# A pre-norm attention and FP4 FFN block on one core: packed weight loads, one matrix for queries and keys, the second norm on ScalarE, a split last step and a new order

## The chip, the core and the metric

The kernel runs on one core of a Trainium2 chip. The metric is the time of one execution in microseconds (us), median of the runs. The engines are TensorE (PE: matmuls and transposes), VectorE (DVE), ScalarE (ACT), GpSimd (POOL) and SyncE (SP, which here only issues DMAs). Each engine takes its own instructions in the order in which they are written and waits on semaphores where the program says so.

## The reference

The input is 2048 rows of 128 floats.

```
xn = layernorm(x)
q, k, v = xn Wq^T + bq, xn Wk^T + bk, xn Wv^T + bv
qk = q k^T                                          # 2048 x 2048
theta = 0.5 + 0.2 sigmoid(qk) + 0.15 tanh(qk) + 0.1 relu(qk)
x2 = x + softmax(theta) v Wo^T + bo
xh = layernorm(x2)
gate, up = fp4(xh) fp4(w_gate)^T, fp4(xh) fp4(w_up)^T      # inner size 352
y = x2 + fp4(silu(gate) * up) fp4(w_down)^T
fp4: in blocks of 16, scale = max|.|/6, round to the grid 0, .5, 1, 1.5, 2, 3, 4, 6, times scale
```

## The kernel before

The 2048 rows are 16 tiles of 128. All of `x` is loaded in four DMAs and normalised first; `xnT` is its transpose. Weights are loaded one DMA each, and `Wk`, `Wq`, `Wo` are transposed on TensorE. Keys and queries are projections of `xnT`, kept as a high and a low fp16 part (`kT_hi`, `kT_lo`, `qT_hi`, `qT_lo`); four `projection("q", g)` give the queries of four tiles each. `Wo Wv` is one matrix, so `vo` holds the values already multiplied by `Wo`.

For a tile i the attention part is: `scores_half(i, h)` for two halves of 1024 keys (PE, three fp16 products each, into PSUM banks 0 to 3); `half_score_tanh`, `score_tanh` and `rectify` of each half (ACT); `tanh_sum` and `theta`, which also takes the row maximum (DVE); `below_maximum` (DVE); `transposes(i, g)` for four groups of 512 columns (PE, banks 4 and 5); `exponential(i, g)` (ACT, gives `probT`); `values(i, g)` (PE, bank 6); then `inverse_denominator` and `residual` (DVE). `scores_half(i + 1, h)` waits for `theta(i, h)`, since it overwrites its banks.

The FFN part runs some tiles behind, in steps numbered by `STEPS`: step n quantises the rows of tile n (128 columns) together with the hidden values of tile n - 2 (352 columns). A step is: `row_maxima`, `row_scales`, `row_inverses` (DVE), `scaled_rows` (POOL), `magnitudes` (ACT), `round_up`, `round_off` (DVE), `fp4_rows` (POOL), `ffn_transposes` (PE), `evacuate_ffn` (ACT). The rows come from `statistics2`, `aggregate2`, `variance_eps2` (DVE), `inverse_deviation` (POOL, a power on 128 x 1) and `normalize2` (DVE). Then `gate`, `up` (PE), `half_tanh` (ACT), `gate_tanh`, `times_up` (DVE), and after the step of the hidden values `down` (PE), `result` (DVE) and the store. The last steps hold less: step 15 the hidden values of tile 13, step 16 the rows of tile 15, step 17 the hidden values of tile 14, step 18 those of tile 15. Steps in `LATE` do `scaled_rows` and `fp4_rows` on DVE.

The order of all this on each engine is written out by hand, with one loop over j = 6 to 9 in the middle. `idle_products` are matmuls whose result nobody reads.

Of the kernel before, what the change touches and what calls it, by code (L numbers as in the profile page):

```python
# [5 lines left out]
def preln_attention_fp4_ffn_kernel(nc, x, Wq, bq, Wk, bk, Wv, bv, Wo, bo, w_gate, w_up, w_down, out):  # L6
# [3 lines left out]
    P = 128  # L10
    S, D = x.shape[1], x.shape[2]
    NT = S // P
    INNER = w_gate.shape[0]
# [13 lines left out]
    LATE = (NT, NT + 2)  # L27
    STEPS += [(None, NT - 3), (NT - 1, None), (None, NT - 2), (None, NT - 1)]

    NORM_ACT = (5, 7)  # L30
# [11 lines left out]
    with ctx:  # L42
# [8 lines left out]
        w_in = sb("w_in", [P, 4, D])  # L51
        bias_col = sb("bias_col", [P, 3])
        bv_cols = sb("bv_cols", [P, P])
# [11 lines left out]
        wT = sb("wT", [P, 3, D])  # L65
# [30 lines left out]
        rs2 = sb("rs2", [P, 1])  # L96

# [20 lines left out]
        s_xin = [sem(f"s_xin{c}") for c in range(4)]  # L118
        s_w = sem("s_w")
        s_bias = sem("s_bias")  # L120
# [15 lines left out]
        s_bvc = sem("s_bvc")  # L136
        s_bvo = sem("s_bvo")
        s_bo2 = sem("s_bo2")
# [3 lines left out]
        KINDS = ("x", "w", "k", "q", "wvo", "vo", "gate", "up", "down")  # L142
# [33 lines left out]
        s_rs = sem("s_rs")  # L176
        s_nm = sem("s_nm")
# [46 lines left out]

        def step_of_rows(i):
            return [r for r, h in STEPS].index(i)

        def step_of_hidden(i):
            return [h for r, h in STEPS].index(i)
# [20 lines left out]
        def quant_cols(n):  # L250
            return slice(0 if has_rows(n) else D, QC if has_hidden(n) else D)
# [32 lines left out]
        def _(pool):  # L284
# [3 lines left out]
                                    base=0, pattern=[[-1, P]], channel_multiplier=1).then_inc(s_ident, 1)  # L288
# [1375 lines left out]
```

## Time and profile before

| | us |
|---|---|
| median of 3 runs (206.84 to 207.06) | 207.05 |
| the profiled execution | 207.02 |
| its span, first to last instruction | 205.0 |
| PE busy | 196.7 |
| DVE busy | 188.8 |
| ACT busy | 162.7 |
| POOL busy | 68.6 |

Busy times are of the span. An instruction's duration includes its start and end, which overlap with its neighbours' on the same engine, so the step from one start to the next is up to a tenth of a us shorter. One f32 product shows as two records in a PE row (x8 is four products of `values`), a transpose as one.

### The profile page before, as it was taken

The page shows a single profiled execution, that of the slowest core. Times are in us where ns is not written, and L with a number is a line of the kernel's source. Part 1 is how long each engine was busy: PE and PEld are TensorE (multiplying, and loading weights), DVE is VectorE, ACT ScalarE, POOL GpSimd, SP SyncE. Part 2 cuts the span into 40 slices and gives each one's busy share as a digit, 9 for nine tenths or more (in the row PEclk, how much of TensorE's full clock was granted, in tenths as well). Part 3 has the DMA queues.
Part 4 walks back from the last instruction along what each step waited for, and adds up shares of the span by engine and source line. Part 5 has one row for each costly group of instructions (what it writes and reads, how often), then busy time and mean ns, then how long its engine had stood idle before and what let it go on. Part 6 is the DMA issues. An engine that isn't in the chain of part 4 may idle for free.

```text
span 205.0 us, 4039 instructions
## 1 busy us (share of the span) xinstructions
PE 196.7 (96%) x1370; PEld 159.1 (78%) x1370; DVE 188.8 (92%) x436; ACT 162.7 (79%) x244; POOL 68.6 (33%) x89
## 2 busy tenths in 40 slices
PE   7899989999999999999999999999999999999794
PEld 7845668687888887787878888878787879897683
DVE  0999999999999999999999999999999999989781
ACT  2179999999999998989898998889997898543220
POOL 1553555014273405050414112513231543244310
PEclk9999999999999999999999999999999999999999
DMA  5700000000000000000000000000000000000000
GB/s 144 220 11 2 3 0 0 5 0 0 3 0 0 2 3 0 0 17 1 14 0 16 2 0 16 13 0 16 0 13 3 3 0 16 0 13 26 23 18 26
DMA packets 4921, 3.21 MB, mean 16 GB/s; under 512 B 870, under 2 KB 4390, under 8 KB 4902
## 3 DMA queue, kind: packets, MB, share of 16 engines
q1 hardware_dynamic: 4326, 2.71, 4.6%
q10 hardware_dynamic: 576, 0.26, 0.5%
q8 instruction: 11, 0.18, 0.4%
q14 instruction: 8, 0.07, 0.1%
HBM read 1.92 MB, written 1.05 MB: 14 GB/s over the span
## 4 chain that ended last, share of the span: by engine, by line
PE 76%; DVE 14%; issue 3%; ACT 3%; DMA 2%; POOL 1%; DVEq 0%; ACTq 0%; POOLq 0%
PE ps L1363 25%; PE ps L1344 19%; PE ps L1351 13%; PE ps L1392 5%; PE ps L1374 4%; PE ps L1382 3%; PE ps L1402 3%; DMA x_sb<-in_L_attn_x_dram 2%; PE ps L1287 2%; DVE xn L747 1%; DVE ub L835 1%; DVE stats L729 1%; DVE qsc L899 1%; PE ps L1308 1%; ACT ps L479 1%
## 5 line engine op out<-in xcount | busy, mean ns | idle before, releaser
L1363 PE MATMUL ps<-vo,probT 128*128 128x129 f32 x512 | 67.7, 275 | 0.0
L1363 PEld LDWEIGHTS ps<-vo,probT 128*128 128x128 f32 x512 | 63.5, 192 | 4.0 <-issue 0.7
L485 ACT ACTIVATE probT<-ps 128x512 f32<-128x512 f32 x64 | 38.1, 609 | 7.8 <-PE ps L1351 7.3
L822 DVE SCALAR_TENSOR_TENSOR th<-th 128x1024 f32<-128x1024 f32 x32 | 39.0, 1217 | 0.1
L1351 PE MATMUL ps<-ident,ub 128*128 128x128 f32 x256 | 36.8, 273 | 0.3 <-ACT probT L485 0.3
L473 ACT ACTIVATE th<-ps 128x1024 f32<-128x1024 f32 x32 | 33.1, 1036 | 2.1 <-PE ps L1344 2.0
L336 POOL TENSOR_TENSOR qv<-qsrc,qsc 128x480 f32<-128x480 f32 (+2 forms) x17 | 16.4, 965 | 54.9 <-DVE qsc L913 54.9
L1351 PEld LDWEIGHTS ps<-ident,ub 128*128 128x128 f32 x256 | 30.0, 141 | 4.9 <-issue 0.5
L479 ACT ACTIVATE ps<-ps 128x1024 f32<-128x1024 f32 x32 | 33.6, 1050 | 0.0
L476 ACT ACTIVATE th<-ps 128x1024 f32<-128x1024 f32 x32 | 33.3, 1042 | 0.0
L331 POOL TENSOR_TENSOR rs<-ve,minus_half 128x1 f32<-128x1 f32 x16 | 14.0, 877 | 31.1 <-DVE ve L869 31.1
L344 POOL TENSOR_TENSOR qdst<-qv,qsc 128x480 f32<-128x480 f32 (+2 forms) x17 | 16.4, 967 | 22.7 <-DVE qv L924 22.7
L835 DVE CUSTOM_DVE_ANT_0 ub<-ps,th,rmax 128x1024 f32<-128x1024 f32 x16 | 20.4, 1278 | 0.2
L835 DVE CUSTOM_DVE_ANT_0 ub<-ps,th 128x1024 f32<-128x1024 f32 x16 | 19.4, 1213 | 0.4 <-ACT ps L479 0.2
L1344 PE MATMUL ps<-kT_hi,qT_hi 128*128 128x512 f16 x64 | 19.1, 379 | 0.7 <-DVE rmax L835 0.7
L842 DVE TENSOR_SCALAR ub<-ub,rmax 128x2048 f32<-128x2048 f32 x15 | 19.2, 1280 | 0.1
L1344 PE MATMUL ps<-kT_hi,qT_lo 128*128 128x512 f16 x64 | 19.0, 379 | 0.0
L1344 PE MATMUL ps<-kT_lo,qT_hi 128*128 128x512 f16 x64 | 19.0, 379 | 0.0
L1411 PE MATMUL ps<-ident 128*128 128x128 f32 x104 | 15.4, 309 | 1.5 <-POOL ident L287 1.5
L1411 PEld LDWEIGHTS ps<-ident 128*128 128x128 f32 x104 | 14.8, 224 | 1.9 <-POOL ident L287 1.5
L518 ACT COPY ffT<-ps 128x512 f32<-128x512 f32 (+2 forms) x19 | 10.1, 534 | 7.5 <-PE ps L1402 7.5
L508 ACT ACTIVATE qm<-qv 128x480 f32<-128x480 f32 (+2 forms) x19 | 10.3, 541 | 6.4 <-POOL qv L336 3.4
(96 smaller groups left out, 290.5 us busy)
## 6 DMA issues: line engine op xcount, KB each, us to landing
x_sb<-in_L_attn_x_dram SPq DMA_DIRECT2D x4, 256.0 KB, 4.9
out_dram<-xbo SPq DMA_DIRECT2D x16, 64.0 KB, 1.7
wgu_in<-in_L_ffn_w_gate_dram SPq DMA_DIRECT2D x1, 176.0 KB
wgu_in<-in_L_ffn_w_up_dram SPq DMA_DIRECT2D x1, 176.0 KB
wd_in<-in_L_ffn_w_down_dram SPq DMA_DIRECT2D x1, 176.0 KB, 5.8
w_in<-in_L_attn_Wk_dram ACTq DMA_DIRECT2D x1, 64.0 KB, 3.9
w_in<-in_L_attn_Wq_dram ACTq DMA_DIRECT2D x1, 64.0 KB, 4.7
w_in<-in_L_attn_Wo_dram ACTq DMA_DIRECT2D x1, 64.0 KB, 5.0
```

What stands on the lines that cost most here:

```text
L336: nc.gpsimd.tensor_tensor(blocks(qv[:, n % 2, c]), blocks(qsrc[:, n % 2, c]), over(scales_of(n)[:, 2, :]), ALU.mult).then_inc(s_v, 1)
L473: nc.scalar.activation(th1[:, i % 2, half(h)], scores[h], ACT.Tanh, scale=0.5)
L476: nc.scalar.activation(th2[:, i % 2, half(h)], scores[h], ACT.Tanh).then_inc(s_tanh[h], 1)
L479: nc.scalar.activation(scores[h], scores[h], ACT.Relu).then_inc(s_relu[h], 1)
L485: nc.scalar.activation(probT[:, i % 2, bank_cols(g)], ps[:, b, :], ACT.Exp, scale=0.1).then_inc(s_exp[g], 1)
L822: nc.vector.scalar_tensor_tensor(out=t, in0=th2[:, i % 2, half(h)], scalar=1.5, in1=t, op0=ALU.mult, op1=ALU.add).then_inc(s_sum[h], 1)
L835: nc.vector.tensor_tensor_reduce(out=ub[:, i % 2, half(h)], in0=scores[h], in1=th1[:, i % 2, half(h)], scale=1.0, scalar=start, op0=ALU.ad ...
L842: nc.vector.tensor_scalar(t, t, rmax[:, i % 2, 1:2], None, ALU.subtract).then_inc(s_below, 1)
L1344: ins = nc.tensor.matmul(scores[h][:, c], q[:, cols], k[:, kc], start=first, stop=last)
L1351: ins = nc.tensor.transpose(ps[:, b, (t % 4) * P:(t % 4 + 1) * P], ub[:, i % 2, t * P:(t + 1) * P], ident[:, :])
L1363: ins = nc.tensor.matmul(ps_pv, probT[:, i % 2, t * P:(t + 1) * P], vo[:, t, 0:VC], start=t == 0, stop=t == NT - 1)
L1411: nc.tensor.matmul(ps[:, b, 0:P], ident[:, :], ident[:, :], start=True, stop=True)
```

## The change

It rewrites the setup, moves the second norm, splits the last step and rearranges all engines' orders.

- Loads: `Wk`, `bk`, `Wq`, `bq` come as one array `w_kq` (128 x 258) and `Wv`, `bv`, `Wo^T` as `w_vo` (128 x 257), laid out on the host; gate and up weights as one array. `x` comes in five loads of 2, 2, 4, 4 and 4 tiles. There are 2 DMAs on ACT's queue where 4 were, and 8 on SP's ahead of the stores where 11 were.
- Queries: from each weight row ACT takes away the mean of row and bias (`weight_means`, `centred_weights`, six instructions), so that applied to xn - 1 the weight gives W xn + b. One product of the centred weights, `qkT`, makes keys whose queries are the rows xn - 1 themselves. `xnT` is evacuated with - 1 (groups 0 and 1 on ACT, 2 and 3 on DVE), and POOL makes `qT_hi` and `qT_lo` from it (`query_rows`, `query_remainders`). The three weight transposes, the four `projection("q")`, their evacuations and remainders, `value_bias` and `output_bias` are gone. Six of the eight pairs of tiles are normalised on ACT, where it was two.
- Second norm: `normalize2` is an ACTIVATE on ACT. POOL computes its bias in two instructions on 128 x 1 (`minus_mean`) behind the power.
- Last tile: its hidden values are two steps, 18 (columns 0 to 255) and 19 (256 to 351); `down(15)` is in two parts.
- Order: the loop's FFN work is at other places; in the end phase `down(9)` and `ffn_transposes(13)` stand ahead of `values(15, 3)`, `round_up(14)` ahead of `inverse_denominator(15)`. Idle products: 13 + 3 at the start where 19 were, none before `scores_half(1, 1)` where 7 were, 18 in the end phase where 26 were.

```diff
-    STEPS += [(None, NT - 3), (NT - 1, None), (None, NT - 2), (None, NT - 1)]
-    NORM_ACT = (5, 7)
+    STEPS += [(None, NT - 3), (NT - 1, None), (None, NT - 2), (None, NT - 1), (None, NT - 1)]
+    PARTS = {len(STEPS) - 2: (0, 2), len(STEPS) - 1: (2, 3)}
+    X_LOADS = ((0, 2), (2, 4), (4, 8), (8, 12), (12, 16))
+    ROWS_DVE = (2, 3)
+    NORM_ACT = (1, 3, 4, 5, 6, 7)
...
+            def query_rows(g):
+                pool.wait_ge(*rows_out(g))
+                nc.gpsimd.tensor_copy(qT_hi[:, bank_cols(g)], xnT[:, bank_cols(g)]).then_inc(s_qhi, 1)
+            def query_remainders(g):
+                pool.wait_ge(s_qhi, g + 1)
+                nc.gpsimd.tensor_tensor(qT_lo[:, bank_cols(g)], xnT[:, bank_cols(g)], qT_hi[:, bank_cols(g)],
+                                        ALU.subtract).then_inc(s_rest["q"], 1)
...
+            def minus_mean(i):
+                pool.wait_ge(s_rs, i + 1)
+                nc.gpsimd.tensor_tensor(shift2[:, 0:1], mv2[:, 0:1], rs2[:, :], ALU.mult).then_inc(s_shift, 1)
+                pool.wait_ge(s_shift, 2 * i + 1)
+                nc.gpsimd.tensor_tensor(shift2[:, 1:2], zero_col[:, :], shift2[:, 0:1],
+                                        ALU.subtract).then_inc(s_shift, 1)
...
             for j in range(6, 10):
                 fp4_rows(j - 4)
+                minus_mean(j - 3)
                 scaled_rows(j - 3)
                 inverse_deviation(j - 2)
...
+            def weight_means(kind):
+                act.wait_ge(s_wvo if kind == "v" else s_wkq, 16)
+                a = ("k", "q", "v").index(kind)
+                nc.scalar.activation(w_scaled[:, a, 0:D + 1], weight_and_bias(kind), ACT.Identity,
+                                     scale=-1.0 / D if kind == "v" else 1.0 / D,
+                                     accum_out=w_mean[:, a:a + 1]).then_inc(s_wmean[kind], 1)
...
+            def normalize2(i):
+                n = step_of_rows(i)
+                act.wait_ge(s_shift, 2 * i + 2)
+                wait(act, *scaled(last_rows(n)))
+                nc.scalar.activation(qsrc[:, n % 2, 0:D], xbo[:, i, :], ACT.Identity, bias=shift2[:, 1:2],
+                                     scale=rs2[:, :]).then_inc(s_nm, 1)
...
+                score_tanh(j, 0)
+                magnitudes(j - 4)
+                rectify(j, 0)
+                exponential(j - 1, 0, 4)
+                half_score_tanh(j, 1)
+                score_tanh(j, 1)
+                exponential(j - 1, 2, 4)
+                rectify(j, 1)
+                normalize2(j - 3)
                 evacuate_ffn(j - 4, 4)
...
-            projection("q", 2, 7)
...
-            projection("q", 3, 7)
```

How the start of ACT's program moves, first before (L424 are the weight loads, L441 the evacuation of the transposed weights, L430 of `xnT`, L447 of keys and queries, L436 the norm):

```order
L424 DMA w_in<-in_L0_attn_Wk_dram 128x128
L424 DMA w_in<-in_L0_attn_Wq_dram 128x128
L424 DMA w_in<-in_L0_attn_Wo_dram 128x128
L424 DMA w_in<-in_L0_attn_Wv_dram 128x128
L426 ACT_TABLE_LOAD
L426 ACTIVATE warm<-ident 128x1
L441 COPY wT<-ps 128x384
L430 COPY xnT<-ps 128x512
L447 ACTIVATE kT_hi<-ps,bias_col 128x512
L430 COPY xnT<-ps 128x512
L447 ACTIVATE qT_hi<-ps,bias_col 128x512
L436 ACTIVATE xn<-x_sb,nmr,rstd1 128x128 x2
```

And the same place of the changed kernel (L515 and L522 centre the weights, L534 evacuates their product, L529 is the norm, L506 the evacuation of `xnT`, L538 of the keys, L546 of the values, L563 the first tanh):

```order
L515 ACTIVATE w_scaled,w_mean<-w_kq_in 128x129 x2
L515 ACTIVATE w_scaled,w_mean<-w_vo_in 128x129
L522 ACTIVATE wc<-w_vo_in,w_mean 128x128
L522 ACTIVATE wc<-w_kq_in,w_mean 128x128 x2
L534 COPY qkT<-ps 128x128
L529 ACTIVATE xn<-x_sb,nmr,rstd1 128x128 x4
L506 ACTIVATE xnT<-ps,minus_one 128x512 x2
L529 ACTIVATE xn<-x_sb,nmr,rstd1 128x128 x2
L538 CAST kT_hi<-ps 128x512
L542 COPY wvoT<-ps 128x128
L538 CAST kT_hi<-ps 128x512
L529 ACTIVATE xn<-x_sb,nmr,rstd1 128x128 x6
```

ACT now handles the weights and twelve norms, and one evacuation of values (L546), ahead of the first tanh (L563).

DVE around the residual of the last tile, before (L856 is `residual(15)`, L851 its reciprocal, L943 `result`, L918 and L924 the rounding of step 14, L881 and L890 the hidden values of tile 13):

```order
L851 RECIPROCAL rden<-ps 128x1
L856 SCALAR_TENSOR_TENSOR xbo<-ps,rden,xbo 128x128
L861 BN_STATS st2<-xbo 128x6
L943 TENSOR_TENSOR xbo<-ps,xbo 128x128
L918 SCALAR_TENSOR_TENSOR qv<-qm,qv 128x480
L924 SCALAR_TENSOR_TENSOR qv<-qm,qv 128x480
L865 BN_AGGR mv2<-st2 128x2
L869 TENSOR_SCALAR ve2<-mv2 128x1
L943 TENSOR_TENSOR xbo<-ps,xbo 128x128
L881 SCALAR_TENSOR_TENSOR ga<-tg,ps 128x352
L890 SCALAR_TENSOR_TENSOR qsrc<-ga,ps 128x352
```

And in the changed kernel (L1021 and L1027 round, L959 and L964 are reciprocal and residual of tile 15, L983 and L993 the hidden values):

```order
L1046 TENSOR_TENSOR xbo<-ps,xbo 128x128
L1021 SCALAR_TENSOR_TENSOR qv<-qm,qv 128x480
L959 RECIPROCAL rden<-ps 128x1
L1027 SCALAR_TENSOR_TENSOR qv<-qm,qv 128x480
L964 SCALAR_TENSOR_TENSOR xbo<-ps,rden,xbo 128x128
L969 BN_STATS st2<-xbo 128x6
L983 SCALAR_TENSOR_TENSOR ga<-tg,ps 128x352
L975 BN_AGGR mv2<-st2 128x2
L979 TENSOR_SCALAR ve2<-mv2 128x1
L993 SCALAR_TENSOR_TENSOR qsrc<-ga,ps 128x352
```

One of two rounding instructions of step 14 now stands ahead of the last residual, and one `result` less stands between it and `ga`.

## Rows read from the trace of the kernel before

**Rows 1.** Windows: length, busy time of each engine, then granted clock

```profile
28.44:182.30 153.86, 153.55 (x1109) 125.55 (x1109) 150.16 (x314) 137.65 (x201) 49.11 (x58) 1.00 0.02 5
182.30:205.00 22.70, 18.24 (x125) 15.36 (x124) 15.85 (x46) 6.23 (x14) 5.65 (x7) 0.99 0.08 24
```

**Rows 2.** Windows of one tile's period: PE, PEld, DVE, ACT, POOL

```profile
93.93:104.14 10.21, 10.21 (x77) 8.40 (x75) 10.06 (x22) 9.13 (x14) 2.94 (x3) 1.00 0.03 7
```

**Rows 3.** The chain that ended last: start, us, what (records)

```profile
94.10 1.29 PE ps L1344 x6
95.39 0.59 PE ps L1374 x2
95.98 0.89 PE ps L1363 x8
...
98.76 0.87 PE ps L1351 x8
99.64 0.67 PE ps L1392 x6
...
183.34 0.44 PE ps L1402 x4
```

**Rows 4.** Waits: who waited for whom, us in total, times, longest

```profile
DVE stats L729 <- DMA x_sb<-in_L_attn_x_dram: 4.7, 1, 4.7
```

**Rows 5.** Timeline of ACT in the first 20 us: start, us, what

```profile
13.32 0.88 ACT L436 ACTIVATE xn<-x_sb,nmr,rstd 128x128 f32<-128x128 f32 x2 [0.15 <-DVE nmr L740]
...
16.15 0.56 ACT L456 COPY vo<-ps 128x512 f32<-128x512 f32 x1
...
18.29 1.02 ACT L473 ACTIVATE th<-ps 128x1024 f32<-128x1024 f32 x1 [0.43 <-PE ps L1344]
```

**Rows 6.** Timeline of PE, 28 to 48 us

```profile
28.44 0.60 PE L1344 MATMUL ps<-kT_hi,qT_hi 128*128 128x512 f16 x2 [0.67 <-DVE rmax L835]
...
45.20 0.59 PE L1344 MATMUL ps<-kT_hi,qT_lo 128*128 128x512 f16 x2
...
46.97 1.02 PE L1287 MATMUL ps<-xnT,wT 128*128 128x512 f32 x2
```

**Rows 7.** DMA issues: KB each, median us from issue to landing

```profile
out_dram<-xbo SPq DMA_DIRECT2D x16, 64.0 KB, 1.7
w_in<-in_L_attn_Wk_dram ACTq DMA_DIRECT2D x1, 64.0 KB, 3.9
w_in<-in_L_attn_Wv_dram ACTq DMA_DIRECT2D x1, 64.0 KB, 5.7
```

**Rows 8.** Groups by line: busy us, mean ns

```profile
L336 POOL TENSOR_TENSOR qv<-qsrc,qsc 128x480 f32<-128x480 f32 (+2 forms) x17 | 16.4, 965 | 54.9 <-DVE qsc L913 54.9
L876 DVE TENSOR_SCALAR qsrc<-xbo,mv,rs 128x128 f32<-128x128 f32 x16 | 5.6, 352 | 1.1 <-POOL rs L331 1.1
```

**Rows 9.** The power on POOL: duration in ns, min/median/max

```profile
L331 POOL TENSOR_TENSOR rs<-ve,minus_half x16: 548/892/1461, 42.6 to 186.4; 128x1 f32<-128x1 f32 x16
```

**Rows 10.** Timeline of PE at the start and at the last values

```profile
1.52 2.71 PE L1411 MATMUL ps<-ident 128*128 128x128 f32 x11 [1.52 <-POOL ident L287]
...
180.29 2.01 PE L1363 MATMUL ps<-vo,probT 128*128 128x129 f32 x16
```

**Rows 11.** Timeline of DVE behind the last values

```profile
182.54 0.35 DVE L856 SCALAR_TENSOR_TENSOR xbo<-ps,rden,xbo 128x128 f32<-128x128 f32 x1
...
190.68 0.52 DVE L924 SCALAR_TENSOR_TENSOR qv<-qm,qv 128x352 f32<-128x352 f32 x1
...
192.09 0.28 DVE L924 SCALAR_TENSOR_TENSOR qv<-qm,qv 128x128 f32<-128x128 f32 x1
...
192.70 0.23 DVE L938 TENSOR_TENSOR qdst<-qv,qsc 128x128 f32<-128x128 f32 x1
...
195.43 0.52 DVE L881 SCALAR_TENSOR_TENSOR ga<-tg,ps 128x352 f32<-128x352 f32 x1
...
202.63 0.29 DVE L943 TENSOR_TENSOR xbo<-ps,xbo 128x128 f32<-128x128 f32 x1 [2.07 <-PE ps L1392]
```

More of the change, by code:

```diff
@@ L721, in _ @@
             evacuate_ffn(17, 0)
+            magnitudes(19)
             evacuate_ffn(18, 0)
+            evacuate_ffn(19, 0)
         @block.vector
@@ L1510, in _ @@
                 if j >= 7:
                     down(j - 7)
-                transposes(j - 1, 2, 4)
-            values(8, 0)
-            transposes(8, 3, 5)
+                scores_half(j, 1)
+                transposes(j - 1, 0, 4)
+            values(7, 0)
+            up(4)
+            values(7, 1)
+            transposes(8, 2, 4)
+            values(7, 2)
+            scores_half(10, 0)
+            ffn_transposes(5, 4)
+            transposes(8, 1, 5)
+            values(7, 3)
+            gate(5)
@@ L1556, in _ @@
-            values(11, 0)
+            transposes(10, 0, 4)
+            up(6)
+            values(9, 3)
+            transposes(10, 2, 4)
+            transposes(10, 1, 5)
+            scores_half(12, 0)
+            ffn_transposes(7, 4)
+            values(10, 0)
+            gate(7)
+            values(10, 1)
+            transposes(10, 3, 5)
+            scores_half(12, 1)
+            values(10, 2)
+            transposes(11, 0, 4)
+            up(7)
+            values(10, 3)
+            scores_half(13, 0)
@@ L1557, in _ @@
+            transposes(11, 2, 4)
+            transposes(11, 1, 5)
+            values(11, 0)
+            ffn_transposes(8, 4)
+            down(4)
             transposes(11, 3, 5)
             values(11, 1)
[L1559 to L1569 removed]
+            scores_half(13, 1)
@@ L1570, in _ @@
+            values(11, 2)
+            gate(8)
+            values(11, 3)
+            up(8)
+            transposes(12, 0, 4)
+            down(5)
+            scores_half(14, 0)
+            down(6)
+            ffn_transposes(9, 4)
             values(12, 0)
             transposes(12, 2, 4)
+            transposes(12, 1, 5)
+            scores_half(14, 1)
+            gate(9)
             transposes(12, 3, 5)
             values(12, 1)
+            up(9)
+            values(12, 2)
             ffn_transposes(10, 4)
-            values(12, 2)
```

1001 lines of the change are left out of this document (498 added, 503 removed).

## The prediction

> **What bounds the kernel now.** I read the busy table first: PE is busy for 96% of the span, DVE for 92%, ACT for 79%. Then the windows: between the start of `scores_half(1, 1)` at 28.44 and the end of `values(15, 3)` at 182.30, PE is busy for 153.55 of 153.86 us [rows 1]. In one tile's period in the middle it is busy for all of 10.21 us, DVE for 10.06 and ACT for 9.13 [rows 2]. So PE bounds the middle, and DVE is right behind it.
>
> The chain's pieces say what a period is made of [rows 3]: two `scores_half` of 1.29, four `values` of 0.89, four `transposes` of 0.44 (half of the 0.87 for eight), `gate` and `up` of 0.59, `down` of 0.67, one `ffn_transposes` of 0.44. That is 2.58 + 3.56 + 1.76 + 1.18 + 0.67 + 0.44 = 10.19 against 10.21 measured: no gap to win there. Summed over the stretch of rows 1 (29 score halves, 64 `values`, 64 `transposes`, 26 `gate` and `up`, about 11.5 `ffn_transposes`, nine `down`, 1.0 of FFN weights, two query projections of 0.9) it is 151.5, so at most 2.4 us are scattered waits of tenths, though a busy row hides them.
>
> What is left is the two ends. The start is a string of latencies: x lands at 4.7 [rows 4], ACT makes its first tanh at 18.29 [rows 5], PE runs without gaps from 28.44 only [rows 6]. The end phase behind `values(15, 3)` takes 22.70 us [rows 1], of which PE's work is not the bound: there the chain of waits runs through DVE's quantisation for two dependent steps, rows of tile 15 and then its hidden values.
>
> **The start.** The changed kernel puts more on ACT ahead of the first tanh: six weight instructions, a copy of 0.25, twelve norms, two `xnT` and two key evacuations, one small copy and one evacuation of values. Two norms take 0.88, a start-to-start of 0.42 each; a 512-column evacuation takes 0.56 [rows 5]. The six centring instructions have a norm's shape, three of them with an accumulator that no row shows: at least 0.42 each, at most 0.6 (between a norm and a 512-column pass), I take 0.5, nearer the norm. Sum: 3.0 + 0.25 + 5.1 + 4 x 0.56 + 0.2 + 0.56 = 11.3 us. They can start when `w_kq` lands. The first 64 KB of weights took 3.9 us to land and the last, issued fourth, 5.7 [rows 7]; `w_kq` is twice 64 KB and issued first at 0.74, so it lands at 4.6 to 6.4, and I take 5.0, since the first x load beside it is half as long. If ACT then never waits, its first tanh starts at 16.3, 2.0 ahead of 18.29; with the late landing or POOL late, at 17.8. The first scores need more than ACT: the key remainders on DVE and the first `query_remainders` on POOL. I place the latter at about 15: POOL has the powers, one residual row, a copy and a subtraction to do, the last two near 1.0 each, since 480 columns take 0.97 [rows 8], and the scores behind it end by 16.4: just in time.
>
> Replaying the next 28 us in the new order with the durations of rows 2 to 6, I find ACT string-tight up to tile 1 and then PE again the bound. Not all of the 2.0 arrives: in the new order the second group of `transposes(0, ...)` uses the bank of the first and waits 1.7 us for its exponential, where the old order put FFN weights and `values` between. `scores_half(3, 1)`, which ends at 45.8 [rows 6], ends at 44.3: 1.5 earlier, of which 0.9 is `projection("q", 2)`. `projection("q", 3)`, the 1.02 row at 46.97 [rows 6] with 0.1 of it overlapped, gives 0.9 more. Start term: -2.4, bounded by -0.9 (only the PE instructions' 1.8 less half, if the loads are late) and -3.8 (the whole 2.0 and both products).
>
> **The middle.** PE's instructions per tile are the same, so 10.19 remains. `normalize2` leaves DVE, where it took 0.35 by the row and some 0.26 start to start [rows 8], and costs ACT 0.42: DVE comes to 9.8 and ACT to 9.55 in 10.2. The query remainders leave DVE too, and POOL at 2.94 in 10.21 [rows 2] has room. I cost the middle at 0, hidden by PE. The cover could fail in the norm's wait. Behind `variance_eps2` now stand a power of 0.55 to 1.46 [rows 9], `fp4_rows` of the step before (0.97), and two small instructions that no row shows: from below they cost something like 0.2, from above the same as the power. That is 1.9 to 5.4 us, 3.6 at the median power of 0.89. In my replay of the loop ACT reaches `normalize2` 3.8 us after the variance. Behind it on ACT wait `evacuate_ffn`, two exponentials and the next tanh, on which PE waits. ACT has 0.65 spare per period, so loss begins at 4.45.
>
> **The end.** Two things move. First, `down(9)` of 0.67 and `ffn_transposes(13)` of 0.44 now stand ahead of the end of `values(15, 3)`, which delays that by 1.1. Second, what follows is shorter. Before, from the end of the last values at 182.3 [rows 10], DVE ends the residual at 182.9, `fp4_rows(16)` at 192.9, starts the last `gate_tanh` at 195.4 and ends the last `result` at 202.9 [rows 11]: 10.6, then 2.5 for PE and ACT, then 7.5, together 20.6. In the new order one of the two roundings of step 14 (480 columns, some 0.6 by the slope of the two rows below) lies ahead of the last residual, behind which another `result` and `gate_tanh` work stands in a better place; replaying DVE's list with the old durations (0.52 for 352 columns, 0.28 for 128 [rows 11]) gives `fp4_rows(16)` at 9.3 instead of 10.6, and the last `gate_tanh` starts at 11.7 instead of 13.1. From there the split: for 256 columns I interpolate 0.4, for 96 columns 0.24. The DVE string up to the last `fp4_rows` holds two more of most operations but overlaps ACT's `magnitudes` and PE's transposes with the other part, and what remains behind it handles 96 columns: transpose 0.2, evacuation 0.25, one product of `down`, `result` 0.29. I get 6.8 instead of 7.5. Together 18.5, a gain of 2.1; bounds 0.5 (the split gains nothing, the fixed part of each instruction eating it, and the reordering half) and 3.5. Net of the 1.1: -1.0. The store takes 1.7 as before [rows 7], and is in both.
>
> **Sum.** -2.4 + 0 + 1.1 - 2.1 = -3.4. Against the profiled execution's 207.02 (span 205.0 and 2.0 around it) this is 203.6; it stands 0.03 below the median of the runs, which changes nothing.
>
> **Rivals.**
>
> A. More comes back (201.6). PE's 2.4 us of scattered waits shrink with DVE lighter by 0.26 per tile. For it: DVE at 10.06 of 10.21 [rows 2] can hardly be never late. Against: almost none of the waits shows as idle. Two of them back gives 201.6.
>
> B. ACT comes late in the middle by little (205.6). It takes 9.55 of 10.2, and its order is strict; 0.15 lost in each of 13 tiles is 2.0. For it: ACT's new order has every piece between two that PE or DVE wait for. Against: 0.65 spare.
>
> C. Slower (209). POOL's string of three small instructions makes `normalize2` hold up ACT's exponentials. At 4.85 us, which is 0.4 over the point where loss begins, 13 tiles lose 5.2: 203.6 + 5.2 = 208.8. It needs the small instructions to take near 1.5 each; it eats the whole gain at 0.26 over, 4.7. For it: the power on a single column takes up to 1.46 [rows 9], so something else than its size sets it. Against: the median is 0.89. The Trainium skill, SBUF — State Buffer (the shared port pair), states that GpSimd and VectorE take a shared port pair by exclusive lock and that the loser is blocked for the other's whole instruction. By that rule the two added instructions are as exposed as the power. The spread of the row agrees; which DVE instruction stood against it isn't shown by it.
>
> D. The start doesn't move (205.2). `w_kq` lands late or POOL's copies are slow (a power-like 1.5 per wait), so that the first scores start where they did: only the two products and half of the end remain.
>
> E. TensorE's clock. With 8 idle products fewer in the end phase and gaps at the start, the clock could fall to 1.2 GHz. Before, the first 11 records, after an engine that had done nothing, took 2.71 us [rows 10], 0.25 each, where 16 of 129 columns took 2.01, 0.12 each, later [rows 10]. If the 4 us of chained PE work in the end phase doubled, it would be 207.6. The granted clock in that stretch was 0.99 [rows 1], at gaps up to 0.8. The Trainium skill, TensorE: Matmul & The Clock Gate (Part 1), states that a gate halves the clock of an array that has been idle.
>
> **How the numbers follow.** My forecast (202.6 to 204.6) has a chance of 0.50, A 0.20, B 0.13, D 0.06, C 0.07, E 0.04. The likeliest gives 203.6. The range reaches down to 201.2, A with its spread and the deeper bounds of the start, and up to 206.0, B and D with theirs; outside lie C, E and tails of A. About 0.2% (0.4 us) is what a measurement of this kernel can tell from no change. Faster: forecast, A, B, D almost whole, 0.88; within 0.2%: 0.04, from E and the edge of B; slower 0.08, from C and part of E.
>
> **What would show it.** In the changed profile the first tanh should start at 16 to 16.8 and the second half's scores of tile 3 end at about 44.3. A period in the middle should be 10.2 with PE busy throughout, DVE near 9.8, ACT near 9.5, and the last values end at about 181.0. From there to the last `result` 18.5 us. I am wrong if ACT waits for POOL ahead of `normalize2` in most tiles, if a period exceeds 10.3, if ACT waits for the weights later than 6.0, or if the last step's two parts end no sooner behind the last `gate_tanh` than 7.5.

## The result and the profile after

The changed kernel takes 204.22 us (median of 5 runs, 204.01 to 205.26) where the kernel before took 207.03 (5 runs on the same chip): a ratio of 0.988, interval 0.9859 to 0.9902. That is 0.6 above the predicted 203.6 and inside the range. The profiled execution took 204.01, its span 201.8 against 205.0. It is the fastest of the five: two took 205.13 and 205.26, so what follows explains a fast execution, and differences of a few tenths between medians below are not told from this spread.

The page's busy line, after:

```profile
PE 190.7 (94%) x1323; PEld 153.3 (76%) x1323; DVE 183.8 (91%) x420; ACT 170.1 (84%) x273; POOL 84.1 (42%) x131
```

The windows that answer to [rows 1, 2]: from the end of `scores_half(3, 1)` to the end of the last values, from there to the end, and one period in the middle (PE, PEld, DVE, ACT, POOL, then granted clock):

```profile
44.71:182.06 137.35, 137.12 (x1002) 113.47 (x999) 130.88 (x274) 124.92 (x191) 55.73 (x85) 1.00 0.02 6
182.06:201.80 19.74, 15.39 (x99) 12.16 (x98) 14.59 (x51) 5.93 (x15) 5.07 (x8) 1.00 0.07 21
94.75:104.96 10.21, 10.21 (x76) 8.38 (x74) 9.77 (x21) 9.78 (x16) 3.87 (x6) 1.00 0.02 6
```

The period is the same 10.21. DVE is busy 0.29 us less in it, ACT 0.65 more. The stretch behind the last values is 3.0 shorter.

ACT at the start, where [rows 5] had the first tanh at 18.29:

```profile
3.76 0.31 ACT L515 ACTIVATE w_scaled<-w_kq_in 128x129 f32<-128x129 f32 x1 [0.61 <-DMA w_kq_in<-in_w_kq_dram]
3.98 0.19 ACT L515 ACTIVATION_READ_ACCUMULATOR w_scaled<-w_kq_in 128x1 f32 x1
...
5.27 0.31 ACT L515 ACTIVATE w_scaled<-w_vo_in 128x129 f32<-128x129 f32 x1 [0.82 <-DMA w_vo_in<-in_w_vo_dram]
...
7.63 0.27 ACT L534 COPY qkT<-ps 128x128 f32<-128x128 f32 x1 [0.94 <-PE ps L1373]
7.92 1.78 ACT L529 ACTIVATE xn<-x_sb,nmr,rstd 128x128 f32<-128x128 f32 x4
...
12.63 0.58 ACT L538 CAST kT_hi<-ps 128x512 f16<-128x512 f32 x1 [0.32 <-PE ps L1379]
...
14.58 1.65 ACT L529 ACTIVATE xn<-x_sb,nmr,rstd 128x128 f32<-128x128 f32 x4 [0.59 <-DVE nmr L857]
...
16.79 1.02 ACT L563 ACTIVATE th<-ps 128x1024 f32<-128x1024 f32 x1
```

`w_kq` is there 1.2 us earlier than I took, and the first tanh 0.5 later. ACT waits for `w_vo` (0.82), the weight product (0.94), a key product (0.32) and a shift `nmr` (0.59). The last is a 128 x 2 instruction on DVE; DVE's and POOL's timelines there:

```profile
7.72 0.15 DVE L857 SCALAR_TENSOR_TENSOR nmr<-mv,rstd 128x2 f32<-128x2 f32 x1
...
13.51 1.04 DVE L857 SCALAR_TENSOR_TENSOR nmr<-mv,rstd 128x2 f32<-128x2 f32 x1
14.47 0.68 DVE L874 TENSOR_TENSOR kT_lo<-ps,kT_hi 128x512 f16<-128x512 f32 x1
```

```profile
13.38 1.15 POOL L347 TENSOR_TENSOR qT_lo<-xnT,qT_hi 128x512 f16<-128x512 f32 x1
```

The same instruction takes 0.15 alone and 1.04 while POOL's subtraction runs, and both end at 14.5 (14.55 and 14.53).

PE where `scores_half(3, 1)` and the last values end, and DVE behind the last values (answers to [rows 6, 11]):

```profile
44.12 0.59 PE L1430 MATMUL ps<-kT_hi,qT_lo 128*128 128x512 f16 x2
...
181.00 1.06 PE L1449 MATMUL ps<-vo,probT 128*128 128x129 f32 x8
```

```profile
181.55 0.66 DVE L1021 SCALAR_TENSOR_TENSOR qv<-qm,qv 128x480 f32<-128x480 f32 x1 [1.61 <-ACT qm L606]
...
182.82 0.34 DVE L964 SCALAR_TENSOR_TENSOR xbo<-ps,rden,xbo 128x128 f32<-128x128 f32 x1
...
190.30 0.23 DVE L1041 TENSOR_TENSOR qdst<-qv,qsc 128x128 f32<-128x128 f32 x1
...
192.92 0.52 DVE L983 SCALAR_TENSOR_TENSOR ga<-tg,ps 128x352 f32<-128x352 f32 x1
...
199.43 0.29 DVE L1046 TENSOR_TENSOR xbo<-ps,xbo 128x128 f32<-128x128 f32 x1 [1.40 <-PE ps L1479]
```

The stretch's milestones give an account of the span's 3.2. `scores_half(3, 1)` ends at 44.71, 1.08 earlier than the 45.79 of [rows 6]. The last values end at 182.06, 0.24 earlier than 182.30. The last result ends at 199.72 instead of 202.92, which makes the end 17.66 instead of 20.62, 2.96 shorter. Between the first two milestones 0.84 is given back: 1.1 of moved work and about 0.6 of scattered waits, less 0.87 for the missing `projection("q", 3)`. The moved work is there in PE's rows between these milestones: 60 records of `down` where there were 54, 50 of `ffn_transposes` where there were 46, which is one of each. The 0.6 is what is left, not a measurement.

### The profile page after: what moved, and what is told of

Its sections match the earlier page's. It is cut to its first block, busy times and chain, and to the rows that moved or that the text cites. A ratio compares the mean times of both kernels' runs of the same rounds, so it can differ in the third digit from the quotient of the medians.

```text
span 201.8 us, 4019 instructions
## 1 busy us (share of the span) xinstructions
PE 190.7 (94%) x1323; PEld 153.3 (76%) x1323; DVE 183.8 (91%) x420; ACT 170.1 (84%) x273; POOL 84.1 (42%) x131
## 4 chain that ended last, share of the span: by engine, by line
PE 62%; DVE 10%; issue 3%; POOL 1%; ACT 1%; DVEq 0%; ACTq 0%; POOLq 0%
PE ps L1449 22%; PE ps L1430 15%; PE ps L1437 11%; PE ps L1479 4%; PE ps L1460 4%; PE ps L1468 4%; PE ps L1490 3%; DVE qv L1021 1%; DVE th L930 1%; DVE qsc L1002 1%; DVE qsrc L993 1%; POOL qdst L398 1%; DVE ga L983 1%; DVE qv L1027 1%; ACT ffT L616 1%
## 5 line engine op out<-in xcount | busy, mean ns | idle before, releaser
L930 DVE SCALAR_TENSOR_TENSOR th<-th 128x1024 f32<-128x1024 f32 x32 | 39.6, 1238 | 1.6 <-ACT th L566 1.5
L563 ACT ACTIVATE th<-ps 128x1024 f32<-128x1024 f32 x32 | 33.0, 1032 | 1.3 <-PE ps L1430 1.0
L377 POOL TENSOR_TENSOR rs<-ve,minus_half 128x1 f32<-128x1 f32 x16 | 10.1, 628 | 36.4 <-DVE ve L979 36.4
L398 POOL TENSOR_TENSOR qdst<-qv,qsc 128x480 f32<-128x480 f32 (+2 forms) x17 | 15.4, 908 | 18.7 <-DVE qv L1027 18.7
L943 DVE CUSTOM_DVE_ANT_0 ub<-ps,th,rmax 128x1024 f32<-128x1024 f32 x16 | 20.2, 1262 | 1.1 <-ACT ps L569 0.3
L943 DVE CUSTOM_DVE_ANT_0 ub<-ps,th 128x1024 f32<-128x1024 f32 x16 | 19.5, 1219 | 0.8 <-ACT ps L569 0.3
L616 ACT COPY ffT<-ps 128x512 f32<-128x512 f32 (+3 forms) x20 | 10.0, 499 | 7.8 <-PE ps L1490 7.6
L606 ACT ACTIVATE qm<-qv 128x480 f32<-128x480 f32 (+4 forms) x20 | 10.5, 527 | 4.4 <-DVE qv L1033 3.5
L1479 PE MATMUL ps<-wdT,ffT 128*128 128x128 f32 (+1 forms) x96 | 13.7, 278 | 0.4 <-ACT ffT L616 0.3
L1479 PEld LDWEIGHTS ps<-wdT,ffT 128*128 128x128 f32 (+1 forms) x96 | 12.3, 191 | 2.0 <-DVE xbo L1046 0.9
```

Of the source, the lines that this page charges most:

```text
L398: nc.gpsimd.tensor_tensor(blocks(qdst[:, n % 2, c]), blocks(qv[:, n % 2, c]), over(scales_of(n)[:, 1, :]), ALU.mult).then_inc(s_xhq, 1)
L563: nc.scalar.activation(th1[:, i % 2, half(h)], scores[h], ACT.Tanh, scale=0.5)
L930: nc.vector.scalar_tensor_tensor(out=t, in0=th2[:, i % 2, half(h)], scalar=1.5, in1=t, op0=ALU.mult, op1=ALU.add).then_inc(s_sum[h], 1)
L943: nc.vector.tensor_tensor_reduce(out=ub[:, i % 2, half(h)], in0=scores[h], in1=th1[:, i % 2, half(h)], scale=1.0, scalar=start, op0=ALU.ad ...
L1479: ins = nc.tensor.matmul(ps_dn, ffT[0:m, n % 2, D + t * P:D + (t + 1) * P], wdT[0:m, t, :], start=t == 0, stop=t == 2)
```

## The experiments

Each was timed beside the kernel before; "changed" is the changed kernel.

**The unsplit last step.**

```diff
-    PARTS = {len(STEPS) - 2: (0, 2), len(STEPS) - 1: (2, 3)}
+    PARTS = {}
-            down(15, 0)
-            down(15, 1)
+            down(15)
```

> The changed kernel with the last tile's hidden values in one step again (352 columns, one down), nothing else changed. Theory (the split is worth what my prediction gave it, part of the 3.0 us by which the end phase shrank): from the start of the last gate_tanh to the end of the last result it takes 7.5 us as before instead of 6.8, so the kernel is 0.7 us slower than the changed one, 204.9 against 204.2, with the stretch ahead of the last gate_tanh unchanged. Rival (the split gains nothing, since each of its extra instructions has a fixed cost, and the order ahead of it did all): within 0.2 us of the changed kernel.

204.95 us (204.76 to 205.23), 0.73 above changed. From the last `gate_tanh`'s start (193.07) to the end of the last result (200.56) it takes 7.5, as before the change; changed takes 6.8. The split is worth the 0.7 of the prediction, and the theory held.

**The second norm back on DVE**, `minus_mean` gone.

```diff
-                nc.scalar.activation(qsrc[:, n % 2, 0:D], xbo[:, i, :], ACT.Identity, bias=shift2[:, 1:2],
-                                     scale=rs2[:, :]).then_inc(s_nm, 1)
+                nc.vector.tensor_scalar(qsrc[:, n % 2, 0:D], xbo[:, i, :], mv2[:, 0:1], rs2[:, :],
+                                        ALU.subtract, ALU.mult).then_inc(s_nm, 1)
```

> The changed kernel with the second norm on VectorE again, just ahead of row_maxima, and GpSimd's two instructions for its bias gone. Theory (PE bounds the middle, the move is worth nothing there; VectorE comes back to about 10.05 of 10.2 us per tile): a period in the middle stays 10.2, the total within 0.5 us of the changed kernel, 203.8 to 204.7. Rival 1 (VectorE's relief is what let the end phase and the early tiles shrink): slower by 1.0 us or more, 205.2 or above. Rival 2 (ScalarE's waits for GpSimd ahead of the norm cost more than the relief): faster by 0.4 us or more.

207.64 us (207.1 to 209.08), ratio 1.0036 [1.002, 1.0052]: all of the gain is gone. The theory fell, and rival 1 came true by far more than its 1.0. A period, by its windows, and two microseconds of the start:

```profile
92.62:102.93 10.31, 10.31 (x76) 8.30 (x75) 10.10 (x22) 9.13 (x14) 2.54 (x4) 1.00 0.03 9
```

```profile
12.00:14.00 2.00, 2.00 (x5) 0.96 (x5) 1.97 (x7) 1.20 (x4) 2.00 (x4) 0.50 0.01 4
```

DVE at 10.10 leaves 0.2, and the period is 0.10 longer at a PE row without a gap. The profiled execution took 208.66, 1.0 above this kernel's median. Its start, which the edit does not touch, was late, with the first scores 1.3 behind changed's: x had landed 1.0 later, and the granted clock had fallen to 0.50 (the third number from the end of the second line), so that a key product took 1.91 where changed has 1.02. From the first scores to the end of the last values (186.24) it loses 2.9 more against changed, and the end takes 18.45 instead of 17.66. So DVE's relief, though it shortens no period against [rows 2], pays for the new order. Only one place for the norm on DVE was tried, ahead of `row_maxima`; another might lose less.

**Before, without `projection("q", 2)` and 3**: tiles 8 to 15 use the queries of tiles 0 to 7, so part of the computation is left out.

```diff
-            projection("q", 2, 7)
-            projection("q", 3, 7)
-                cols = bass.ts(i, P)
+                cols = bass.ts(i % 8, P)
```

> The kernel before, with the query projections of groups 2 and 3 left out (product, evacuation and remainder); tiles 8 to 15 take the queries of tiles 0 to 7, so their output is not the reference's. Theory (PE bounds from tile 2 on, so each product's 0.87 us comes off whole): 1.5 to 1.8 us faster than before, 205.3 against 207.0. Rival (ACT and VectorE are as close to the bound there, and the PE time turns into waits): 0 to 0.8 us faster.

206.22 us (206.16 to 206.47), 0.76 below before, not 1.8: the rival came. `scores_half(3, 1)` ends 0.23 earlier, but 0.18 of that is there at the first tanh (18.11 instead of 18.29), ahead of both projections, so leaving out `projection("q", 2)` brought next to nothing by then. `scores_half(4, 0)` starts 0.84 earlier. PE work left out there comes back only in part. That ACT and DVE set the pace in that stretch fits this, and no run shows it alone.

**Four more POOL subtractions behind `minus_mean`.**

```diff
+                pool.wait_ge(s_shift, 6 * i + 2)
+                nc.gpsimd.tensor_tensor(shift2[:, 0:1], zero_col[:, :], shift2[:, 1:2],
+                                        ALU.subtract).then_inc(s_shift, 1)
...
-                act.wait_ge(s_shift, 2 * i + 2)
+                act.wait_ge(s_shift, 6 * i + 6)
```

> The changed kernel with four more subtractions on 128 x 1 in GpSimd's string ahead of the second norm's bias, 0.19 us and a semaphore each, about 0.27 from start to start, so 1.1 us more between variance and norm in every tile. Theory (ACT's waits for GpSimd already begin in some tiles, 1.4 us in four of them, and ACT has about 0.4 us spare per period): ACT waits in most tiles, a period grows to 10.5 or more, and the kernel becomes 2 to 8 us slower. Rival (the spare of the other engines hides it as it hid the two instructions): within 0.5 us of the changed kernel.

216.76 us (216.48 to 216.85), 12.5 above changed: more than either expectation had. The groups of waits, first of changed, then here (who waited for whom, us in total, times, longest), and a period:

```profile
ACT qsrc L588 <- POOL shift L384: 1.4, 4, 0.5
```

```profile
ACT qsrc L600 <- POOL shift L396: 18.7, 15, 1.9
DVE qsc L1014 <- ACT qsrc L600: 11.8, 13, 1.4
```

```profile
84.13:94.99 10.86, 10.45 (x76) 8.45 (x75) 9.86 (x21) 9.29 (x15) 4.65 (x10) 1.00 0.02 6
```

1.1 us more on POOL in every tile makes 18.7 of waiting on ACT and a period of 10.86 instead of 10.21. Of the profiled execution's loss, 10.8 lies between `scores_half(3, 1)` and the last values and 2.0 in the end. Rival C's mechanism is real, and the changed kernel stands just short of it: it already waits 4 times.

**`minus_mean` ahead of `fp4_rows` on POOL.**

```diff
-                fp4_rows(j - 4)
                 minus_mean(j - 3)
+                fp4_rows(j - 4)
```

> The changed kernel with one swap in GpSimd's loop over j = 6 to 9: the two instructions for the norm's bias stand ahead of fp4_rows (1.0 us) instead of behind it, so the bias is ready about 1 us earlier in tiles 3 to 6 and fp4_rows 0.4 us or more later. Theory (ScalarE waits for the bias there, but PE is still covered): ScalarE's waits ahead of the norm shrink in these tiles and the total stays within 0.3 us of the changed kernel. Rival (these waits are what makes the middle 0.6 us longer than its PE work): faster by 0.4 us or more.

205.58 us (205.39 to 205.7), 1.36 above changed; both expectations fell. Timelines in one period, changed first (POOL, DVE), then this kernel, and its period:

```profile
83.56 1.00 POOL L398 TENSOR_TENSOR qdst<-qv,qsc 128x480 f32<-128x480 f32 x1
84.52 1.22 POOL L382 TENSOR_TENSOR shift<-mv,rs 128x1 f32<-128x1 f32 x1
```

```profile
84.47 1.23 DVE L930 SCALAR_TENSOR_TENSOR th<-th 128x1024 f32<-128x1024 f32 x1
```

```profile
84.77 0.19 POOL L382 TENSOR_TENSOR shift<-mv,rs 128x1 f32<-128x1 f32 x1
...
85.17 1.00 POOL L398 TENSOR_TENSOR qdst<-qv,qsc 128x480 f32<-128x480 f32 x1
```

```profile
85.57 1.69 DVE L930 SCALAR_TENSOR_TENSOR th<-th 128x1024 f32<-128x1024 f32 x1
```

```profile
85.25:95.58 10.33, 10.33 (x77) 8.29 (x76) 10.20 (x21) 9.52 (x15) 2.88 (x6) 1.00 0.03 9
```

ACT's waits for `scaled_rows`, in changed and then here:

```profile
ACT qm L606 <- POOL qv L390: 0.9, 3, 0.4
```

```profile
ACT qm L606 <- POOL qv L390: 3.8, 5, 0.9
```

In changed the first instruction of `minus_mean` takes 1.22 instead of 0.19, because `tanh_sum` runs, and ACT waits for the bias for only 1.4 us in all. Here ACT no longer waits for the bias, but `fp4_rows` comes together with `tanh_sum`, which takes 0.46 longer, on the engine that has nothing to spare: DVE is busy for 10.20 of a period of 10.33. ACT now waits 3.8 us for POOL's `scaled_rows` instead, which in turn waits for a reciprocal on DVE; that agrees with DVE being late, and no run separates the two. 0.6 of the profiled execution's loss is a later start (the four-load experiment shows of what).

**`transposes(0, 1)` ahead of `transposes(0, 2)`**, on PE, and their exponentials on ACT.

```diff
-            exponential(0, 2, 4)
             exponential(0, 1, 5)
+            exponential(0, 2, 4)
```

> The changed kernel with transposes(0, 1) ahead of transposes(0, 2), and their exponentials likewise: the PE wait of 1.08 us for the first exponential of tile 0, which holds bank 4, is filled with the transposes into bank 5. Theory (PE's 1.08 us idle there costs the start what my replay said): 0.3 us faster at scores of tile 2, since those also wait for VectorE's theta of tile 1, which ends 0.3 before they start, and 0 to 0.3 us in the total. Rival (ACT sets the pace of the first four tiles): nothing, within 0.1 at the scores of tile 4.

204.36 us (204.2 to 204.46): nothing, as the rival had it. PE's wait for the first exponential shrank from 1.08 to 0.65. Counted from the first tanh, `scores_half(2, 0)` came 0.2 earlier and `scores_half(4, 0)` did not. So the bank conflict that I put 1.7 us on is not what holds the first tiles.

**No idle products in the end phase**: all 18 are gone.

```diff
-            idle_products(2, 3)
-            idle_products(4, 3)
-            idle_products(2, 3)
-            idle_products(3, 3)
-            idle_products(7, 3)
```

> The changed kernel without the 18 idle products of the end phase. Theory (the clock does not fall, PE's gaps there are below what it needs for that): within 0.3 us of the changed kernel, granted clock 0.99 or more in the end phase. Rival E (the clock falls to 1.2 GHz): PE's products in the last 10 us take twice as long, 1 to 3 us slower.

205.55 us (204.81 to 206.91), 1.3 above changed; the profiled execution, at 206.68, is one of its slower ones. Its windows (the third number from the end is the granted clock), and then one of changed:

```profile
188.00:190.00 2.00, 0.91 (x7) 0.75 (x8) 1.97 (x6) 0.31 (x1) 0.79 (x1) 1.00 0.11 33
190.00:192.00 2.00, 1.43 (x8) 1.19 (x9) 0.97 (x6) 0.97 (x3) 0.78 (x1) 0.77 0.07 21
192.00:194.00 2.00, 2.00 (x7) 1.50 (x7) 1.05 (x2) 0.21 (x2) 0.63 (x1) 0.50 0.04 12
194.00:196.00 2.00, 1.19 (x5) 0.54 (x4) 1.50 (x5) 0.43 (x1) 0.15 (x1) 0.88 0.00 0
196.00:198.00 2.00, 0.12 (x1) 0.15 (x2) 1.87 (x10) 0.96 (x3) 0.00 (x0) 0.98 0.00 0
198.00:200.00 2.00, 1.91 (x8) 1.51 (x8) 1.34 (x5) 0.05 (x1) 0.00 (x0) 0.50 0.11 33
```

```profile
192.00:194.00 2.00, 1.71 (x11) 1.24 (x10) 1.93 (x6) 0.46 (x1) 0.78 (x1) 1.00 0.00 0
```

Without them PE was busy for 0.91 of 2.0 us, and the granted clock then fell to 0.50, which is 1.2 GHz. It rose again while PE was busy, and fell a second time behind two microseconds in which PE did next to nothing (0.12). `down(13)` and `down(14)` took 1.49 and 1.60 instead of 0.84 and 0.91, and the end took 20.19 instead of 17.66. Rival E names a real mechanism; the 18 idle products of the end phase keep it off there.

**DVE's order around `residual(15)` as before.**

```diff
-            result(9)
-            round_up(14)
             inverse_denominator(15)
-            round_off(14)
             residual(15)
             statistics2(15)
+            result(9)
+            round_up(14)
+            round_off(14)
```

> The changed kernel with VectorE's order around the last residual as before: the reciprocal, residual and statistics of tile 15, then result(9) and both roundings of step 14. Theory (my prediction's reordering term: a rounding ahead of the residual is worth its 0.6 us, with what follows): the last values' end is unchanged and the end phase is 0.6 to 1.3 us longer. Rival (the order there is worth nothing, since VectorE now arrives with time to spare and waits for ScalarE's magnitudes; the gain is that it is no longer late): within 0.3 us of the changed kernel.

205.97 us (205.52 to 206.08), 1.75 above changed. From the last values (182.70) to the last result (201.89) it takes 19.19, 1.53 more than changed, above the theory's 0.6 to 1.3; the profiled execution (206.08) also had its first tanh 0.64 later. DVE now stands idle ahead of the reciprocal, with the rounding still to do behind it:

```profile
182.74 0.17 DVE L959 RECIPROCAL rden<-ps 128x1 f32<-128x1 f32 x1 [2.30 <-PE ps L1449]
...
183.73 0.65 DVE L1021 SCALAR_TENSOR_TENSOR qv<-qm,qv 128x480 f32<-128x480 f32 x1
184.41 0.66 DVE L1027 SCALAR_TENSOR_TENSOR qv<-qm,qv 128x480 f32<-128x480 f32 x1
```

**`shift(3, 0)` ahead of the gate and up maxima on DVE.**

```diff
             shift(2, 1)
+            shift(3, 0)
             gate_up_maxima()
             remainder(0, 7)
-            shift(3, 0)
```

> The changed kernel, with one pair of small instructions moved on DVE in the start: the norm's shift for pair (3, 0), 128 x 2, now stands ahead of the maxima over the gate and up weights instead of behind them. In the changed kernel it started at 13.51 us, took 1.04 us because it came together with POOL's subtraction qT_lo, and ACT waited 0.59 us for it ahead of the norm, on the way to the first tanh. Theory: ACT's string sets the first tanh, so the wait's removal brings the first tanh from 16.79 to about 16.2, and all behind it; the time is 0.4 to 0.6 us below the changed kernel's, about 203.7. Rival: the first scores wait for DVE's key remainder kT_lo (0.81 us of waiting in the changed kernel), which moves back as much as the shift moves forward, so the time stays within 0.2 us of the changed kernel's 204.2. The landing of the loads moves the start of each kernel by up to 0.6 us, so the reading is by the wait of ACT and the first tanh counted from the landing.

204.28 us (204.06 to 204.57), the same as changed. The wait of 0.59 is gone, and the first tanh comes 11.38 us behind the start of the second statistics, which wait for x's second load, where changed has 12.01 (16.79 less 4.78). But x landed 0.63 later in this execution, and 0.4 is lost again right after, at the first `tanh_sum`. So the total is the rival's, but not by the rival's way: counted from the landing, the first scores did come 0.6 sooner. The same instruction in changed, then here:

```profile
20.44 1.56 DVE L930 SCALAR_TENSOR_TENSOR th<-th 128x1024 f32<-128x1024 f32 x1
```

```profile
20.55 1.89 DVE L930 SCALAR_TENSOR_TENSOR th<-th 128x1024 f32<-128x1024 f32 x1
```

**`x` in four loads.**

```diff
-    X_LOADS = ((0, 2), (2, 4), (4, 8), (8, 12), (12, 16))
+    X_LOADS = ((0, 4), (4, 8), (8, 12), (12, 16))
```

> The changed kernel with x in four loads of 4 tiles each, as in the kernel before, instead of five of 2, 2, 4, 4 and 4. Nothing else differs. Theory: the split of the first load lets DVE start at 3.6 instead of 4.7 us, but ACT's string from the weights to the first tanh sets the start, and the statistics have 2 us in hand before the first norm, so the time rises by 0 to 0.5 us (204.2 to 204.7). Rival: DVE's string (statistics, norms' shifts, key remainders) sets the first scores, so that the whole 1.1 us of later landing arrives and the time is about 205.3.

205.14 us (205.08 to 205.54), 0.9 above changed, near the rival. The statistics start at 4.82 and the first tanh at 17.83, 1.04 later than changed. `w_kq` landed later here too, but the weights were done when ACT waited for DVE's shift `nmr`:

```profile
5.00 0.31 ACT L515 ACTIVATE w_scaled<-w_kq_in 128x129 f32<-128x129 f32 x1 [1.84 <-DMA w_kq_in<-in_w_kq_dram]
...
8.06 0.27 ACT L534 COPY qkT<-ps 128x128 f32<-128x128 f32 x1 [0.58 <-PE ps L1373]
8.96 1.78 ACT L529 ACTIVATE xn<-x_sb,nmr,rstd 128x128 f32<-128x128 f32 x4 [0.63 <-DVE nmr L857]
```

In the unsplit, `transposes(0, 1)`, no-idle and mean-first kernels the first tanh stands 12.00 behind the second statistics (at 4.93, 5.03, 5.03, 5.38), and it does not follow the weights (ACT begins on `w_kq` at 3.67, 3.65, 4.03, 3.58). So DVE's statistics, not ACT's weights, time the start. That is the 0.6 of start by which executions differ. It also says what the setup's rewrite brought: with `x` in four loads and the statistics at 4.82, near the 4.7 of [rows 4], the first tanh is 0.46 earlier than before; the other 1.04 of the 1.50 are the split load.

**The moved shift, and the end**: `result(14)` behind the last `fp4_rows`, the last part in another bank.

```diff
             round_up(19)
-            result(14)
             round_off(19)
             fp4_rows(19)
+            result(14)
...
-            ffn_transposes(19, 0)
+            ffn_transposes(19, 1)
```

> The changed kernel with the moved shift of the experiment before last and two changes at the end, meant to beat both kernels: result(14) on DVE stands behind the fp4_rows of the last part instead of ahead of it, and the last part's two transposes and its evacuation use another PSUM bank than the first part's. Theory: result(14) takes about 0.3 us on DVE between two instructions of the chain that ends last, so the end from the last values to the last result is 17.3 to 17.5 instead of 17.66 us, on top of whatever the moved shift gives; 203.4 to 203.8. Rival: DVE waits there anyway for the down product or for ACT, so the end stays at 17.66 and the time is that of the kernel with the moved shift alone.

204.03 us (203.9 to 205.44). The end takes 17.52 instead of 17.66. The last `fp4_rows` starts 4.78 behind the last `gate_tanh` for 4.85: half the rival is right, since `round_off` waits for `round_up` where `result(14)` stood. In total it can't be told from changed.

**The same, with the gate and up reciprocal earlier.**

```diff
             gate_up_scales()
+            gate_up_inverses()
             down_maxima()
             evacuate_rows(2, 2)
-            gate_up_inverses()
```

> The kernel with the moved shift and the changed tail, and one more DVE instruction moved: the reciprocal of the gate and up weights' scales now stands directly behind the scales, ahead of the down weights' maxima and of the evacuation of xnT's third group, so that POOL's four instructions which wait for it (two wgu_q of 1.03 us, wd_q of 0.78, the subtraction qT_lo of 1.15) start about 0.9 us sooner. In the two kernels with the moved shift the first theta's input, tanh_sum(0, 0), started about 20.4 to 20.55 us and took 1.89 us where the changed kernel's took 1.56 and the middle's 1.23, and POOL's qT_lo ran from 20.20 to 21.35 at that time. Theory: DVE and POOL block each other, so with qT_lo over at about 20.4 tanh_sum(0, 0) takes 1.2 to 1.3 us, the first row maximum comes 0.4 us sooner, and the whole kernel comes to 203.5 to 203.7 us against 204.0 of the one before it. Rival: the first tiles are paced by ACT's string, or the later xnT evacuation delays the keys by the 0.5 us that the reciprocal takes; then the time stays at 204.0 or rises to 204.5. The landing of the loads moves the start by up to 0.6 us in either case; the length of tanh_sum(0, 0) and the time from the first tanh to the scores of tile 3 are read beside the median.

203.72 us (203.6 to 204.04), ratio 0.9843 [0.983, 0.9857]: 0.3 below the one above, 0.5 below changed, and the fastest here. Its interval overlaps that of the one above [0.9843, 0.9888] and hardly clears changed's. The profiled executions tell more: from the start of the second statistics to the end of the last result it takes 194.47, the one above 194.60 and changed 194.94, so the gains are 0.13 and 0.47. The first `tanh_sum` on DVE, and POOL's subtraction, which is over before it:

```profile
20.58 1.22 DVE L930 SCALAR_TENSOR_TENSOR th<-th 128x1024 f32<-128x1024 f32 x1
```

```profile
19.11 1.15 POOL L347 TENSOR_TENSOR qT_lo<-xnT,qT_hi 128x512 f16<-128x512 f32 x1
```

1.56 and 1.89 have become 1.22, as the theory had it; most of the 0.67 does not reach the end.

## Why the prediction came out, and where it did not

The total was 0.6 off, and the change of the span (3.2 measured, 3.4 predicted) only 0.2. Some of that is luck: the last values came 1.1 later than predicted (182.06 for 181.0), and the end behind them was 0.8 shorter (17.66 for 18.5).

**The start, -2.4: too large.** The first tanh started at 16.79 for 16.3, and `scores_half(3, 1)` ended at 44.71 for 44.3; by then 1.08 had come, for 1.5. My premise that ACT's string from `w_kq` on sets it failed. `w_kq` landed at 3.76, not 5.0, and ACT's own work took 10.4 us, not 11.3 (13.03 less 2.67 of waits), since the six centring instructions took 2.1 and not 3.0. The waits filled it up, and the first tanh follows DVE's statistics, as the four-load kernel shows. The term for the query products was mis-sized: 1.8 predicted, 0.76 measured on the kernel before. The 1.7 us of bank conflict that I took off did not show as a loss: with the order swapped nothing came back.

**The middle, 0: right for a period, wrong in the sum.** The period is 10.21, with DVE at 9.77 and ACT at 9.78 (0.2 above the 9.55). But about 0.6 of scattered waits came on top over the stretch. And "I cost the middle at 0, hidden by PE" says too little of the norm: taken back, it loses 3.4.

**The move of `down(9)` and `ffn_transposes(13)`, +1.1,** was not undone in a run by itself. PE's rows show the moved instructions, one `down` (0.67) and one `ffn_transposes` (0.44), and the account above takes their length as the cost.

**The end, -2.1: too small.** From the last values to the last result 17.66, not 18.5. The split gave the 0.7 as worked out (6.8 from the start of the last `gate_tanh`). The reordering was mis-sized: 1.3 predicted, and undoing it alone costs 1.53. The 0.7 left of 2.96 fits DVE arriving on time: it waits 1.61 for ACT ahead of `round_up(14)`, and the kernel with the norm on DVE takes 0.8 more for the end; no run has that alone. My replay began with DVE as late as before. `fp4_rows(16)` ended at +8.5, not +9.3, the last `gate_tanh` started at +10.9, not +11.7.

**The rivals.** A (201.6) had the scattered waits shrink; by the account above they grew. B (205.6), ACT a little late in the middle, is in part what happened: 1.4 us of waiting for POOL, in 4 places. C did not occur, but the four-subtraction kernel shows its mechanism a step away: 1.1 us on POOL costs 12.5. I had put the likely string from the variance to the norm at 3.6 and the point at which loss begins at 4.45. In the tiles of the loop it took 3.0 in changed, where ACT already waited 0.2 to 0.5, and 4.1 with the four subtractions, where the period grew by 0.65. So the string was shorter than I had it, and by this estimate (4.1 less 0.65) loss begins at about 3.45, a whole us earlier than I said. D did not occur.

E did not occur in the profiled execution, and 18 idle products fewer in the end phase cost 1.3. But of changed's five executions the slowest, 205.26, has a mean granted clock of 0.991, where the others have 0.999 or 1.0, and 54 timed executions of the kernel before never fell below 0.998. The unsplit kernel, the one with the moved shift and changed tail, and the one with the norm on DVE have one such execution each (0.990 to 0.992), and the last of these was profiled: the clock fell in the start, behind two microseconds in which PE was busy for 0.71. So E came in part, in the one trace that shows it at the start, which the prediction named but gave no price. Whether the fewer idle products of the start bring it on was not tested.

**The pieces do not add up.** Taking back the norm (3.4), the order around `residual(15)` (1.75), the split load (0.9) or the split step (0.7) costs 6.8 in sum, where the whole change brought 2.8. Each was taken back with the others in place, in an order arranged for all of them, so none of these is what the piece alone would have brought to the kernel before.

## What to carry to other kernels

Where two engines are both above 90%, cost a moved instruction on both sides: relief that shortens no period may still pay for an order, and show up at the end, where the relieved engine arrives on time. Before moving small instructions on POOL or DVE, look at what the other of the two runs at that moment: which of them comes first decides who pays. And look for the load that the longest string of small instructions waits for. Here it was `x`, not the weights: splitting it brought the first tanh 1.04 forward, everything else in the setup 0.46. Compare starts from its landing.

## What the runs showed of the hardware

- **DVE and POOL hold each other up for whole instructions, in both directions, where the DVE instruction reads two tiles of SBUF.** On DVE 128 x 2 took 1.04 instead of 0.15, and 128 x 1024 took 1.69 or 1.89 instead of 1.22; on POOL 128 x 1 took 1.22 instead of 0.19. The short ones ended with the other engine's instruction (14.55 and 14.53, 85.74 and 85.70); each `tanh_sum` ended 1.1 behind POOL's (87.26 and 86.17 in the mean-first kernel), where a whole one takes 1.22, that is, it did nearly all its work after it. A `gate_tanh`, one of whose inputs is in PSUM, was not held up: it took 0.51 beside POOL's `scaled_rows` (both start at 89.47 in changed), for 0.52 elsewhere. The Trainium skill, SBUF — State Buffer (SBUF: two separate sides), states that the pair of ports they share is an exclusive lock, and that a DVE operation with two SBUF inputs takes part in it against a GpSimd operation that reads SBUF; the traces agree, all the lengthened DVE instructions being of that kind and the `gate_tanh` not. I had it as a danger to POOL's string alone; DVE paid too.
- **The granted clock** fell to 0.50 in the no-idle kernel after stretches in which PE was busy for 0.91 and 1.43 of 2.0 us, stood there while PE was then busy throughout 2.0 us, rose to 0.88 and 0.98, and fell again after a stretch with PE busy for 0.12. PE's products took 1.8 times as long at 0.50 (a `down` 1.49 and 1.60 for 0.84 and 0.91). The Trainium skill, TensorE: Matmul & The Clock Gate (Part 1), describes a gate that halves the clock; these windows agree with it on the size of the step.
- **An accumulating ACTIVATE** of 128 x 129 (0.31) shows a second instruction of 0.19 us behind it. The two overlap, and the pair takes 0.41 from start to end, less than the 0.5 I had put in for one.
- **129 KB of weights** landed 3.0 us after issue in changed's profiled execution, less than the 3.9 of 64 KB in the kernel before [rows 7]. It differs between executions: ACT began on them at 3.76 in this one and between 3.58 and 4.75 in others with the same loads.
